# Filler products and 32-row stacks in a causal attention with 8-wide heads

## The edit

Two things are done in the first attention. Filler products are added: a product of a 128 x 128 identity with a 128 x 512 mask, in bf16, written to the slot that the product behind it overwrites. Ten stand ahead of the first maximum of each item. On the diagonal steps, the first 0, 1, 2 or 3 maxima that the plan has put in a step (its first, second, third or fourth diagonal step) get one each. And the products of maxima and of scores read all 32 rows of a quarter instead of 24 and 25; the rows behind the 25th are filled with zeros in both operands, where ones were, and the 25th with zeros in q and ones in k.

```diff
--- before.py
+++ after.py
@@ -442,7 +442,8 @@
     G = 4
     HG = H // G
     KM = 3 * DA
-    KB = KM + 1
+    ROWS = 32
+    WARM = 10
     LAG = 2
     NBUF = 4
     MARGIN = 3
@@ -529,6 +530,11 @@
         assert done == len(todo)
         maxima = [[job for job in todo if job[:2] == ("max", c)] for c in range(len(self.ITEMS))]
         self.first_max, self.last_max = [jobs[0] for jobs in maxima], [jobs[-1] for jobs in maxima]
+        self.warm = {job: self.WARM for job in self.first_max}
+        for n in self.DIAGONAL:
+            step = [job for jobs in self.at[self.HG * (n + self.LAG):self.HG * (n + self.LAG + 1)] for job in jobs]
+            for job in [job for job in step if job[0] == "max"][:self.offset(n) // P]:
+                self.warm[job] = self.warm.get(job, 0) + 1
         for c, n in enumerate(self.LAST):
             self.at[self.HG * (n + self.LAG + 1)].insert(0, ("turn", c))
         self.index = {}
@@ -564,7 +570,7 @@
                 staged += 1
             sp.wait_ge(self.m_done, self.index["row", c] + 1)
             for i in range(self.HG):
-                sp.dma_start(self.q[gr][32 * i + self.KM:32 * i + self.KB, j * C:(j + 1) * C].bitcast(F32)
+                sp.dma_start(self.q[gr][32 * i + self.KM:32 * i + self.KM + 1, j * C:(j + 1) * C].bitcast(F32)
                                  .rearrange("p (t q) -> p t q", q=P),
                              self.mrow[TPC * i:TPC * (i + 1), c % 2, :].bitcast(F32))\
                     .then_inc(self.rows_in[c % 2], 16)
@@ -748,7 +754,9 @@
             j, gr = self.ITEMS[c]
             if job == self.first_max[c]:
                 pe.wait_ge(self.staged[j][gr], 32)
-            rows, out = slice(32 * i, 32 * i + self.KM), self.m[m % self.SLOTS]
+            for i_warm in range(self.warm.get(job, 0)):
+                nc.tensor.matmul(self.m[m % self.SLOTS], g.identb, g.masks4, start=True, stop=True)
+            rows, out = slice(32 * i, 32 * i + self.ROWS), self.m[m % self.SLOTS]
             if t == TPC:
                 nc.tensor.matmul(out, g.identb, g.masks4, start=True, stop=False)
                 for b in range(TPC):
@@ -781,7 +789,7 @@
             pe.wait_ge(self.rows_in[c % 2], 16 * self.HG * (c // 2 + 1))
         if u >= self.SCORES:
             pe.wait_ge(self.exp_done, u - self.SCORES + 1)
-        rows = slice(32 * i, 32 * i + self.KB)
+        rows = slice(32 * i, 32 * i + self.ROWS)
         nc.tensor.matmul(self.s[u % self.SCORES][:, off:C], self.k[gr][rows, kt * P:(kt + 1) * P],
                          self.q[gr][rows, j * C + off:(j + 1) * C], start=True, stop=True)\
             .then_inc(self.st_ready, 1)
@@ -1445,7 +1453,7 @@
                 sp.dma_start(att.tables[:, 0, :], t["cos"]).then_inc(att.tables_in, 16)
                 sp.dma_start(att.tables[:, 1, :], t["sin"]).then_inc(att.tables_in, 16)
                 for which in range(2):
-                    sp.dma_start(att.stacks[which, :, att.KM:, :], t["ones"]).then_inc(att.filled, 16)
+                    sp.dma_start(att.stacks[which, :, att.KM:, :], t["pads"][which]).then_inc(att.filled, 16)
                 for dst, src in later:
                     sp.dma_start(dst, src).then_inc(g.w_late, 16)
                 att.sync_load(sp)
@@ -1645,6 +1653,8 @@
     masks = np.zeros((P, 2, P), np.float32)
     masks[:, 0][rows[:, None] > rows[None, :]] = NEG
     masks[:, 1][rows[None, :] > rows[:, None]] = NEG
+    pads = np.zeros((2, H, 32 - 3 * DA, T), np.float32)
+    pads[1, :, 0] = 1
     arrays = {
         "x": a["L0_attn_a_x"],
         "wa": np.stack([wq, wq[:, turned], wk, wk[:, turned], wv], axis=1),
@@ -1664,7 +1674,7 @@
         "anc": anc.astype(bf16),
         "nright": right,
         "masks4": np.tile(masks[:, 1], (1, TPC)).astype(bf16),
-        "ones": np.ones((H, 32 - 3 * DA, T), np.float32),
+        "pads": pads,
         "cos": cos,
         "sin": sin,
     }
```

## What the kernel has to compute

```python
q, k, v = jnp.split(x @ Wqkv + bqkv, 3, axis=-1)      # each to (B, 16, T, 8)
q, k = _rope(q, ROPE_THETA), _rope(k, ROPE_THETA)
scores = jnp.einsum('bhqd,bhkd->bhqk', q, k) * D ** (-0.5)
scores = jnp.where(causal[None, None], scores, -jnp.inf)
weights = jax.nn.softmax(scores, axis=-1)
out = jnp.einsum('bhqk,bhkd->bhqd', weights, v)
```

## Where the time went without the edit

| what | value |
|---|---|
| time, median of 3 | 2185.92 us (2176.74 to 2192.13) |
| the profiled execution | 2178.65 us, span 2176.9 us |
| mean granted TensorE clock over the span | 0.811 |
| TensorE matmul busy | 1983.3 us (91%) |
| VectorE busy | 1379.2 us (63%) |
| ScalarE busy | 1315.8 us (60%) |
| GpSimd busy | 766.1 us (35%) |

### One profiled run, no edit

The page is one execution under the profiler, slowest core; times in us unless marked ns, Lnnn a source line. Parts: engine busy times, 40 slices in busy tenths (PEclk is TensorE's granted clock), DMA queues, the critical chain, the costliest instruction groups (busy, mean ns, idle before and its releaser), DMA issues. The chain is left out here.

```text
span 2176.9 us, 33368 instructions
## 1 busy us (share of the span) xinstructions
PE 1983.3 (91%) x9629; PEld 1168.9 (54%) x9660; DVE 1379.2 (63%) x2552; ACT 1315.8 (60%) x2661; POOL 766.1 (35%) x705
## 2 busy tenths in 40 slices
PE   5999999999998869679999999999999999998698
PEld 3443333323232347446666666666666666666675
DVE  6666655667520176667777777777777877763665
ACT  1244434445445457437887777778787787873275
POOL 1110100000000147404554555545455555553176
PEclk8555555557555579759999999999999999999899
DMA  8202000000000000000000000000000000002200
GB/s 288 69 1 69 1 1 1 1 1 1 1 1 0 1 10 0 3 6 8 11 13 11 10 10 13 8 13 10 13 10 10 10 10 13 10 11 95 67 1 19
DMA packets 53506, 45.23 MB, mean 21 GB/s; under 512 B 36848, under 2 KB 42864, under 8 KB 52848
## 3 DMA queue, kind: packets, MB, share of 16 engines
q1 hardware_dynamic: 53392, 43.97, 6.5%
HBM read 27.83 MB, written 17.83 MB: 21 GB/s over the span
## 5 line engine op out<-in xcount | busy, mean ns | idle before, releaser
L208 POOL TENSOR_TENSOR lo<-pb,hi 128x512 fp32r<-128x512 f32 (+3 forms) x432 | 523.1, 1223 | 561.4 <-ACT hi L199 561.3
L631 ACT ACTIVATE a_p<-banks 128x512 f32<-128x512 f32 (+3 forms) x640 | 303.1, 534 | 383.1 <-PE banks L785 380.4
L685 DVE TENSOR_REDUCE a_mpart<-banks 128x1 f32<-128x512 f32 (+4 forms) x640 | 352.6, 605 | 226.6 <-PE banks L760 134.2
L306 ACT ACTIVATE pb<-banks 128x512 f32<-128x512 f32 (+3 forms) x640 | 341.2, 533 | 217.3 <-PE banks L343 98.4
L409 PE MATMUL banks<-hi,b_v 128*66 128x512 f32 (+3 forms) x1280 | 461.3, 368 | 0.8 <-POOL lo L208 0.6
L243 DVE TENSOR_REDUCE mpart<-banks 128x1 f32<-128x512 f32 (+3 forms) x640 | 374.2, 606 | 136.5 <-PE banks L360 97.9
L343 PE MATMUL banks<-b_q,b_k 128*128 128x512 f32 (+7 forms) x1280 | 373.3, 373 | 14.3 <-ACT pb L306 9.2
L199 ACT ACTIVATE hi<-pb 128x512 fp32r<-128x512 f32 (+3 forms) x640 | 358.2, 560 | 0.0
L785 PE MATMUL banks<-a_q,a_k 25*128 25x512 f32 (+3 forms) x640 | 285.0, 667 | 39.5 <-ACT a_p L631 34.6
L785 PEld LDWEIGHTS banks<-a_q,a_k 25*128 25x128 f32 x640 | 122.5, 287 | 323.8 <-issue 194.0
L606 POOL TENSOR_SCALAR_AFFINE_SELECT a_p<-a_p 128x256 f32<-128x256 f32 x128 | 52.2, 408 | 647.4 <-ACT a_p L631 647.3
(11 more groups left out here) (121 smaller groups left out, 2336.9 us busy)
## 6 DMA issues: line engine op xcount, KB each, us to landing
att_b<-b_att SPq DMA_DIRECT2D x64, 128.0 KB, 2.0
pb<-att_b SPq DMA_DIRECT2D x16, 512.0 KB, 3.2
qk_stacks<-a_part SPq DMA_DIRECT2D x24, 256.0 KB, 3.7
a_q<-qk_stacks SPq DMA_DIRECT2D x16, 256.0 KB, 5.1
a_k<-qk_stacks SPq DMA_DIRECT2D x16, 256.0 KB, 5.1
b_wh<-in_w_heads SPq DMA_DIRECT2D x17, 128.0 KB, 2.1
a_tables<-in_cos SPq DMA_DIRECT2D x1, 1024.0 KB, 5.6
a_tables<-in_sin SPq DMA_DIRECT2D x1, 1024.0 KB, 7.6
```

The source lines that it names most:

```text
L208: where.tensor_tensor(g.lo[:, n % NB, off:C], g.pb[:, n % NB, off:C], g.hi[:, n % NB, off:C].bitcast(F32), ALU.subtract)\
L306: nc.scalar.activation(g.pb[:, n % NB, off:C], self.st[n % 2][:, off:C], ACT.Exp, scale=self.D ** -0.5).then_inc(self.exp_done, 1)
L631: nc.scalar.activation(self.p[:, n % self.NBUF, i, off:C], self.s[u % self.SCORES][:, off:C], ACT.Exp, scale=DA ** -0.5).then_inc(self.exp ...
L685: nc.vector.tensor_reduce(top, piece, axis=AX.X, op=ALU.max).then_inc(self.m_done, 1)
```

## Forecast, written ahead of the run

TensorE at the low clock was taken to bound the first attention. Steps beside maxima save about 195 us and the tail 15, fillers take back 60: net 150 us, giving 2035 us, range 1965 to 2150.

## Measured

The kernel now needs 2.7% less time.

The changed kernel took 2129.01 us (median of 4 executions, 2127.37 to 2129.77) against 2189.03 us for the kernel before in the same comparison (median of 4, 2176.74 to 2195.78). The ratio is 0.9731, with a 95% interval of 0.9685 to 0.9777: 60 us, or 2.7%, faster. The profiled execution has a span of 2126.6 us against 2176.9 us.

The account below looks back on a forecast made before the run.

Parts of the forecast that it names:

- What bounded the first attention: First attention, about 90 to 760 us: TensorE sets the pace, busy 94 of 100 us at a granted clock of 0.50.
- 130 of 160 steps at 2.8 instead of 4.3 us save 195 us: First attention before 650 us: about 130 steps run beside maxima and get shorter at the full clock, saving about 195 us.
- Ten dense products lift the clock: Heads of items in the first attention: ten filler products raise TensorE's clock from 0.50; no separate size given.
- The steps hold it and the diagonal fillers bridge most diagonals: First attention after a burst: steps keep the clock full, as after 507 us, and fillers carry it over most diagonals.
- Padding should cost nothing by itself: Products of maxima and scores: reading 32 rows instead of 24 or 25 adds no time.
- The fillers take back 60 us: Heads and diagonals of items: filler products cost 60 us; at most 156 at the low clock, under 80 at the full.
- The tail: End of the first attention, where VectorE is idle and a step takes 3.6 us: 15 us counted as gain.
- The way to slower: First attention: clock stays low or falls at each diagonal, fillers cost time, about 2270 us; slower by over 1%: 0.12.

Follow-up runs that it names:

- run 2127: Not a label: 2127 is a time in us, the fastest run of the changed kernel without any filler, 32 rows kept (2150.04 us, 2127.00 to 2151.33).

## Afterwards

### Why the prediction was right in direction and wrong in size

The forecast was 2035 us, 150 us less; 2129 us came, 60 us less. The direction held and the time lies in the range of 1965 to 2150 us, but the gain forecast was two and a half times the one measured.

**What bounded the first attention: right.** TensorE paced it at a granted clock of 0.50 (1.2 GHz), busy for 94 of 100 us. The Trainium skill, page "TensorE: Matmul & The Clock Gate", section "What's actually happening", says that the gate follows how busy the engine has been recently and that activity releases it. These traces agree only in part: in the changed kernel a dense burst of 128-row products released it each time, but in the kernel before 347 of 365 us busy with 24 and 25 rows, from 141.3 to 506.3 us, did not.

**The main cause of the gain: the clock was full for 338 of 631 us in the first attention instead of 31 of 688, and that took both halves of the change.** Ten 128-row fillers in a row raise the clock: with all fillers but 24 and 25 rows as before, it rose after each cold burst (one that begins at the low clock) all the same. The 32 rows hold it: with 24 and 25 rows it fell again after 17 us on the mean instead of 28, was full for 236 us only, and the kernel took 2190.0 us beside 2189.5 for the kernel before. With 28 rows it took 2162.0 us. The 32 rows without any filler gave 2150.0 us, and from run to run 2127 to 2151; in the one trace of it the clock was full for 88 us.

**"130 of 160 steps at 2.8 instead of 4.3 us save 195 us": the step that failed.** It took a mean for the length of each step: 4.5 us from a count of ScalarE's instructions over 100 us, 4.3 in the sum. Over the 132 steps beside maxima the mean was indeed 4.4 us. But in the trace of the kernel before a regular step at the low clock takes 4.03 us, from the start of the value products of one step to that of the next (start, length in us):

```profile
499.91 1.90 PE L800 MATMUL banks<-a_p,a_v 128*9 128x512 f32 x8
...
503.94 1.90 PE L800 MATMUL banks<-a_p,a_v 128*9 128x512 f32 x8
```

The mean is above that because steps at the heads and ends of items are longer. With the change 102 of the 132 steps ran wholly at the full clock, at 2.86 us each, as forecast; but these same steps had taken 3.92 us and not 4.3, so that they gave 1.06 us each and not 1.5. The other 30, at the heads and ends of items, had taken 6.2 us each, and they did not drop: they took 8.0, since the clock is low for most of their time and most fillers stand there (146 of 238, about 59 us). Counted from the first exponential of a step to that of the next, the 102 fell from 400 to 292 us, and the 30 rose from 186 to 239 us. So 108 us won became 55, where the forecast had 195 less its 60 for fillers, 135.

**"Ten dense products lift the clock": right.** All 14 cold bursts of the changed kernel did, 2.2 to 5.6 us after their start. It is not quite sure: without the diagonal fillers one of 15 failed, and so did one of 15 with 28 rows. Five in place of ten did so in 6 of 14 cases, and the kernel took 2168.9 us.

**"The steps hold it and the diagonal fillers bridge most diagonals": half right.** The clock fell near most ends of items all the same, 12 times in the first attention with the fall in the tail. But the fillers on the diagonals did something: without them it was full for 259 us, and the kernel took 2144.6 us.

**"Padding should cost nothing by itself": true, but the forecast gave it no part in holding the clock.** A score product takes 0.79 us at the low and 0.50 us at the full clock with 25 and with 32 rows. Had the change been made without the padding, the forecast of 2035 us would have been 155 us off.

**"The fillers take back 60 us": too small.** A burst is spent mostly at the low clock, since it is needed only there. Of 219 fillers that the trace recorded 140 began at the low clock, where one starts 0.42 us after another (3.81 us for nine); 79 at the full clock, 0.22 us (1.95 us for nine). The plan has 238 (160 at the heads and 78, not 96, on the diagonals); scaled to them that makes 152 x 0.42 + 86 x 0.22 = 83 us.

**The same in two numbers.** Eight traces, of the kernel before, of the changed one and of six variants of it, fit one account to within 10 us each: attention time = 706 us - 0.46 x time at full clock + time of the fillers. The 706 and the 0.46 are fitted to the eight, so that it is a summary and no independent proof. For the change: 706 - 0.46 x 338 + 83 = 634 us, measured 631; for the kernel before 706 - 0.46 x 31 = 692, measured 688. By it the clock gave 0.46 x (338 - 31) = 141 us where the forecast counted 195 + 15 = 210, and the fillers took 83 where it counted 60.

**The tail: 15 us counted, 1 us came.** The last 28 steps took 102 us before and 101 us after. The clock fell within 5 us of the last maximum; from there on a step has only its scores and values. With a burst and two fillers a step added there, it held to the end and the kernel took 2103.4 us, 26 us less.

**The sum.** To the end of the maxima 586 us became 530 (-55, first exponential to that of step 132); the first exponential came 7 us later, since two bursts stand ahead of it; the tail gave 1. That is about -50 us, the difference of the two profiled spans (2176.9 and 2126.6). The medians differ by 60 because the profiled execution of the kernel before is one of its faster ones.

**The way to slower** was that the clock stays low or falls at each diagonal and the fillers run at the low clock for nothing, 2270 us. With 24 and 25 rows that came half true: by the same account 0.46 x (236 - 31) = 94 us won by the clock and 88 us of fillers cancelled. With 32 rows and five fillers at a head in place of ten, about a third of the gain was left (22.6 us).

Not settled: why the clock falls at most ends of items even with 32 rows and diagonal fillers. The products there are narrow, and some of those for the maxima, four of 128 columns, follow one another in one quarter. Whether that is the reason is a guess, since no kernel here changed them. Nor was it tried whether the rows matter more in the maxima or in the scores.

### What to carry to other kernels

Read the granted clock beside the busy share: an engine that is 94% busy with products of few rows can run at half speed for its whole stage. Here two things had to be bought separately, a dense burst of products of all 128 rows that raised the clock, and 32 rows in place of 24 and 25 in each product (rows padded with zeros cost no time here) that kept it up longer. Price the burst at the low clock, because that is where most of it ran, count how often it will be needed, and look for stages where the work that kept the clock up ends. Before multiplying a saving per step by a number of steps, set the regular steps apart from the long ones at the heads and ends of a loop: here only the regular ones got shorter.

### What the runs showed of the hardware

- The rows that a product reads changed how long the clock stayed up, though not the product's own duration: with the same fillers 236, 277 and 338 us at full clock for 24 and 25, 28 and 32 rows.
- Matmul busy time does not tell the clock: the changed kernel held 1.00 through 5 us with 4.35 us busy, and in the next 5 us, with 4.36 us busy, it fell to 0.50. The last maxima lie in the first of the two stretches.
- Score and maximum products of different quarters do run side by side: at 290.21 us one of each starts in the same 10 ns. The Trainium skill, page "TensorE: Matmul & The Clock Gate", section "Why this matters for your kernels", says that slices of 32 partitions in different row groups run at the same time, and the trace agrees.
- Ten 128-row products in a row raised the clock nearly always, not always: in the five traces with bursts of ten, 70 of the 72 that began at the low clock had a rise within 6 us; five in a row, 6 of 14.
- Runs of one kernel scatter with the clock that they were granted. With the fillers and 24 and 25 rows ten runs went from 2178.4 us at a mean clock of 0.868 over the span to 2208.0 us at 0.850. The scatter was 2.4 us with the whole change and 2.3 us with the tail filled, four runs each. Why it is so small there is not shown.
